# Relative-position attention: moving a tile's final sum behind the next tile's output on VectorE

## What was changed

On VectorE, `result` of the tile ahead and the copy of its residual follow `onat` and `values`. GpSimd takes its waits in the matching order. The turned output goes to bank psB instead of psD. TensorE waits for the final sum of an earlier tile before it writes a projected output; the first tile with one is unrolled.

```diff
@@ GpSimd
             with pool.Fori(1, TILES - 2) as t:
+                key_blocks(work5, "a5", t + 1)
                 root(t * 2 + (N5 + 1))
-                key_blocks(work5, "a5", t + 1)
                 root(t * 2 + (N5 + 2))
+            key_blocks(work5, "a5", TILES - 1)
             root(N5 + 2 * TILES - 3)
-            key_blocks(work5, "a5", TILES - 1)
@@ ScalarE
-            def attn_turned_out(pre, t):
+            def attn_turned_out(pre, t, ps):
                 act.wait_ge(sem(pre + "_oT_ps"), t + 1)
-                act.activation(oT[:, :, :], psD[:, 0:D].rearrange("p (c q) -> p c q", c=KC),
+                act.activation(oT[:, :, :], ps[:, 0:D].rearrange("p (c q) -> p c q", c=KC),
                                ACT.Copy).then_inc(sem(pre + "_oT"), 1)
...
-                attn_turned_out("a5", t)
+                attn_turned_out("a5", t, psB)
@@ VectorE
                 tt(w["s"], score, bc(mx[:, 0:H], 2, LQ), ALU.subtract).then_inc(sem("a5_s"), 1)
-                if before is not None:
-                    result(before, t * 2 + (N5 + (1 if left else 0)))
-                    ch(dve.tensor_copy(res5[0], res5[1]))
                 if left > 0:
                     keys(t + 1)
...
                 if left > 0:
                     values(t + 1)
+                if before is not None:
+                    result(before, t * 2 + (N5 + (1 if left else 0)))
+                    ch(dve.tensor_copy(res5[0], res5[1]))
+                if left > 0:
                     ch(tt(res5[1], xn[:], borow, ALU.add))
@@ TensorE
                 if before is not None:
+                    if first:
+                        pe.wait_ge(sem("a5_oT"), 1)
+                    else:
+                        pe.wait_ge(sem("a5_done"), before)
                     attn_result("a5", before, a5_w[:, 3])
...
-                attn_turned_out("a5", t)
+                attn_turned_out("a5", t, psB)
...
-            with pe.Fori(1, TILES - 1) as t:
+            tile(1, 0, True, first=True)
+            with pe.Fori(2, TILES - 1) as t:
                 tile(t, t - 1, True)
             tile(TILES - 1, TILES - 2, False)
+            pe.wait_ge(sem("a5_done"), TILES - 1)
             attn_result("a5", TILES - 1, a5_w[:, 3])
```

More of the change, by code:

```diff
@@ L739, in tile @@
                     values(t + 1)
-                attn_turned_out("a2", t)
+                attn_turned_out("a2", t, psD)
             act.wait_ge(sem("g_set"), 2)
@@ L1565, in attn_weighted, with attn_turned_out @@
                 ins.then_inc(sem(pre + "_o"), 1)
-            def attn_turned_out(pre, t):
+            def attn_turned_out(pre, t, bank):
                 pe.wait_ge(sem(pre + "_on"), t + 1)
                 for c in range(KC):
-                    ins = pe.transpose(psD[:, c * P:(c + 1) * P], onat[:, c * P:(c + 1) * P], ident[:])
+                    ins = pe.transpose(bank[:, c * P:(c + 1) * P], onat[:, c * P:(c + 1) * P], ident[:])
                 ins.then_inc(sem(pre + "_oT_ps"), 1)
@@ L1896, in corners, with tile @@
                 ins.then_inc(sem("a5_scores"), 1)
-            def tile(t, before, more):
+            def tile(t, before, more, first=False):
                 content(t)
```

## The computation

```python
q, k, v = (split_heads(h @ W + b) for W, b in ((Wq, bq), (Wk, bk), (Wv, bv)))   # 16 heads of 16
scores = einsum('bhqd,bhkd->bhqk', q, k) / scale
c2p = take_along_axis(einsum('bhqd,hpd->bhqp', q, pos_k), c2p_pos, -1)
p2c = swapaxes(take_along_axis(einsum('bhkd,hpd->bhkp', k, pos_k), p2c_pos, -1), -1, -2)
probs = softmax(scores + (c2p + p2c) / scale)
out = einsum('bhqk,bhkd->bhqd', probs, v) @ Wo + bo + h        # h = layernorm(x)
out = layernorm(out, eps=1e-7) * ln_scale + ln_bias
x = x + out
```

## Baseline

| what | value |
|---|---|
| median of 3 runs | 1606.75 us (1605.95 to 1607.76) |
| the profiled execution | 1608.21 us, span 1606.4 us |
| TensorE busy over the span | 1401.4 us, 87% |
| VectorE, ScalarE, GpSimd busy | 905.6, 712.5, 270.9 us |
| score subtractions of the eight tiles (L1329) start at | 1125.78, 1145.27, 1168.51, 1193.41, 1216.53, 1239.75, 1264.72, 1282.73 us |
| from first subtraction to second (no sum of a tile ahead) | 19.49 us |
| projection L1449 of 16 products, tiles that begin at 1216.53 and at 1239.75 | 2.02 and 3.76 us |
| granted TensorE clock, 1250 to 1259 and 1262 to 1268 us | 0.50 and 1.00 |
| VectorE makes the rows `xn` for the projection (L928), in the tile of 1239.75, at | 1252.81 us, for 0.41 us |

### One profiled run, no edit

How to read it: one execution, slowest core, us unless ns; L and a number is a source line. 1 busy time by engine, 2 the same in 40 slices (tenths; PEclk the granted TensorE clock), 3 DMA queues, 4 the chain that set the end, 5 groups by cost and what they waited for, 6 DMA issues and landing times.

```text
span 1606.4 us, 32770 instructions
## 1 busy us (share of the span) xinstructions
PE 1401.4 (87%) x13476; PEld 992.8 (62%) x13476; DVE 905.6 (56%) x1902; ACT 712.5 (44%) x1175; POOL 270.9 (17%) x256
## 2 busy tenths in 40 slices
PE   4597777799999999999999999996767549999998
PEld 2375555356656666666666666664434337888887
DVE  2243677465476767677777777763565662322222
ACT  1231222234266666666666666772222133334331
POOL 0001112000010101010101010101011044445552
PEclk9798888799999999999999999998778758999999
DMA  9991000100000000000000000004332202111110
GB/s 291 292 290 40 0 0 0 41 0 0 1 22 23 22 23 22 22 22 22 22 22 22 23 22 22 2 2 85 48 52 44 34 0 79 40 39 39 39 40 27
DMA packets 127088, 73.85 MB, mean 46 GB/s; under 512 B 75764, under 2 KB 122628, under 8 KB 126724
## 3 DMA queue, kind: packets, MB, share of 16 engines
q1 hardware_dynamic: 126980, 72.26, 16.4%
HBM read 66.48 MB, written 5.77 MB: 45 GB/s over the span
## 4 chain that ended last, share of the span: by engine, by line
PE 60%; issue 32%; DVE 3%; POOL 2%; ACT 2%; POOLq 0%; DMA 0%; SPq 0%; DVEq 0%; ACTq 0%
PE psS L1948 11%; PE psA L1728 8%; PE psS L1715 7%; PE psC L1742 6%; PE psD L1676 5%; PE psD L1683 5%; PE psB L1728 4%; PE psB L1670 2%; PE psB L1960 2%; PE psA L1960 1%; PE psC L1960 1%; PE psD L1960 1%; PE psB L1454 1%; PE psD L1454 1%; ACT arena L799 1%
## 5 line engine op out<-in xcount | busy, mean ns | idle before, releaser
L1177 DVE TENSOR_SCALAR_CACHE_REDUCE arena<-psS 128x1604 f32<-128x1604 f32 x128 | 234.1, 1829 | 160.3 <-PE psS L1715 160.3
L792 ACT ACTIVATE arena<-arena,least 128x1604 f32<-128x1604 f32 x128 | 209.0, 1633 | 29.3 <-DVE arena L1177 29.3
L1728 PEld LDWEIGHTS psA<-ident,arena 128*128 128x128 f32 x1024 | 114.6, 141 | 98.3 <-issue 68.6
L1728 PE MATMUL psA<-ident,arena 128*128 128x128 f32 x1024 | 162.6, 281 | 6.6 <-ACT arena L799 5.8
L1397 DVE TENSOR_TENSOR region<-region,psS 128x512 f32<-128x512 f32 x64 | 44.0, 688 | 146.3 <-POOL hid_low L625 95.5
L799 ACT ACTIVATE arena<-psA 128x512 f32<-128x512 f32 x128 | 76.5, 597 | 108.4 <-PE psA L1728 108.4
L1715 PE MATMUL psS<-relbuf,region 32*128 32x400 f32 (+1 forms) x1024 | 122.2, 546 | 0.6 <-ACT relbuf L780 0.6
L1742 PE MATMUL psC<-arena 128*32 128x128 f32 (+1 forms) x3328 | 115.5, 275 | 1.0 <-DVE cT L1201 1.0
L1728 PE MATMUL psB<-ident,arena 128*128 128x128 f32 (+1 forms) x640 | 112.6, 274 | 0.0
L1948 PE MATMUL psS<-x_high,w_high 128*128 128x512 f32 x256 | 100.9, 394 | 12.9 <-DVEq L1389 12.9
L513 POOL TENSOR_TENSOR rstd<-ve,mhalf 128x1 f32<-128x1 f32 x56 | 30.8, 550 | 457.0 <-DVE ve L923 418.5
(11 more groups left out here) (320 smaller groups left out, 2717.8 us busy)
## 6 DMA issues: line engine op xcount, KB each, us to landing
arena<-in_ctxT SPq DMA_DIRECT2D x8, 1601.0 KB, 8.2
arena<-in_ctx SPq DMA_DIRECT2D x16, 768.0 KB
region<-in_ctxT SPq DMA_DIRECT2D x16, 600.0 KB, 4.0
region<-in_L_ffn_w12T SPq DMA_DIRECT2D x16, 512.0 KB, 4.3
rel_scratch<-relbuf SPq DMA_DIRECT2D x18, 256.0 KB, 3.6
region<-in_L_ffn_w3T SPq DMA_DIRECT2D x8, 512.0 KB, 5.6
relbuf<-rel_scratch SPq DMA_DIRECT2D x64, 64.0 KB, 2.4
region<-in_ctxT SPq DMA_DIRECT2D x16, 200.5 KB, 2.5
```

The lines of the kernel that those rows point to most:

```text
L792: act.activation(p4[p % 2], p4[p % 2], ACT.Exp, bias=least4[:, p % 2:p % 2 + 1], scale=-1.0, accum_out=total4[:, j, p:p + 1]).then_inc(sem ...
L1177: ts(p4[p % 2].rearrange("p (r k) -> p r k", r=QTR), psS[:, :].rearrange("p (r k) -> p r k", r=QTR)[:, :, 0:WQ], -1.0, None, ALU.mult, ALU ...
L1728: ins = pe.transpose((psA, psB)[g % 2][0:KEYS4[k], i_ * P:(i_ + 1) * P], p4[p % 2][:, k * P:k * P + KEYS4[k]], ident[:])
```

## Expected

The prediction took each fifth-stage tile as a loop of VectorE, then TensorE and ScalarE, then VectorE, with TensorE's clock as the price. Its terms, -2.5 + 5 + 4.5 + 1 = 8 us, gave 1614 us, range 1603 to 1622.

## Measured

The kernel needs nearly the same time, 0.23% more.

| kernel | median us | spread |
|---|---|---|
| before | 1607.01 | 1605.95 to 1609.86, 8 runs |
| after | 1611.29 | 1610.15 to 1612.31, 8 runs |

The ratio is 1.0023, with a 95% interval of 1.0014 to 1.0032. The profiled execution of the changed kernel has a span of 1609.6 us, against 1606.4.

The account below looks back on a forecast made before the run.

Parts of the forecast that it names:

- Stretched operations undisturbed: Fifth stage, VectorE: two operations beside GpSimd's key blocks fall to about 0.42 us each, saving 1.4 us.
- one net saving of 2.5 us: Next tile's turn on TensorE at 13.8 instead of 14.35 us: 0.5 us saved in each of five tiles.
- The wait of 1.6 us for the weighted values: VectorE, before the output: an idle wait of 1.6 us that the final sum used to fill.
- rows at 13.2 against 13.1 us after the subtraction: Normalised rows on VectorE: ready 13.2 us after the score subtraction, against 13.1 before.
- turn 0.5 us earlier: TensorE turns the next tile's rows at 13.8 instead of 14.35 us after the subtraction, in five tiles.
- TensorE's idle time moves to just before the projection, which then runs at half clock in all five tiles: Projection on TensorE after the turn: 3.76 us at half clock against 2.02; 5 us more in all.
- Position and corner products at 4.5 us more, as they follow the slow projection: TensorE products after the projection: also at half clock, some 4.5 us more.
- The last tile about 1 us longer, as its result waits for the sum ahead: End of the fifth stage: the last tile loses about 1 us waiting for the preceding tile's final sum.
- The strongest way to the other side: Content products keep TensorE awake, every projection takes 2.02 us, two slow tiles mended: 1602 us; chance of faster 0.18.

## Afterwards

### Why the prediction was right, and where a term of it was wrong

The forecast was 1614 us, in a range of 1603 to 1622, and slower; the measured median is 1611.29 us against 1607.01, a ratio of 1.0023 (1.0014 to 1.0032). The forecast change was 8 us, the measured one 4.3: the signs and the mechanism held, one term was too large by 4.1 us, and one was right only as a sum.

The fifth block works eight tiles, 0 to 7. A tile is followed here from its score subtraction on VectorE to the next one. "The turn" is the moment at which TensorE transposes the normalised rows of the next tile; it then projects them in 16 products. The "output" is the weighted values divided by the sums, and the "final sum" is the normalisation and addition of the result of the tile ahead.

**The main cause: VectorE's new order gives up 17 us, and GpSimd's new order hides most of it.** With VectorE's order alone put back, the kernel took 1594.3 us. With GpSimd's order alone changed in the kernel before, it took 1597.4 us, against 1607.5 of the kernel before beside it. So the change joins a gain of 10 to 13 us with a loss of 17 us, and 4.3 us remain. The traces of the kernel with VectorE's old order put back and of the changed kernel say where the 17 are (the old order first; tile 0: 18.01 and 19.57 us; tiles 1 to 5: 110.32 and 122.32; tile 6: 15.60 and 16.23; tile 7: 16.77 and 19.51). In tile 0 no final sum stands, and its 1.6 us are not VectorE's order: the value products took 1.12 and 1.92 us there, so about 15 of the 17 us lie in tiles that the order touches. The 12.0 us of tiles 1 to 5 fall in two halves:

- 6.1 us lie behind the turn of the next tile's rows, where TensorE projects. TensorE stands idle for 3.4 to 5.2 us directly before that turn, and the 80 products of five projections take 18.6 us instead of 13.6. Filling the idle time with seven needless products a tile took 8.4 us off the changed kernel (1602.9 us), at unchanged VectorE order: the projections then took 11.1 us in all.
- 5.9 us lie ahead of that turn. VectorE has its reciprocal ready and waits 1.6 to 2.3 us a tile for the weighted values (9.1 us in five tiles), with the final sum still to do. When the final sum was put between reciprocal and output, key blocks and sums still in the lead, this wait was gone, tiles 1 to 5 took 109.7 us, and the kernel took 1598.0 us.

**Stretched operations undisturbed: right.** The forecast took 1.4 us a tile off, for two VectorE operations beside GpSimd's key blocks (1.12 and 1.15 us before) that would take 0.42 each. They take 0.41 and 0.43, and the rows come 1.43 us earlier with GpSimd's order alone. The forecast held this gain and what VectorE's order costs ahead of the turn in one net saving of 2.5 us; the runs parted them. The Trainium skill, page "SBUF — State Buffer", section "SBUF: two separate sides", says that VectorE and GpSimd share a pair of ports that one instruction holds alone; by that, the trace agrees: in one tile before, GpSimd's two key-block operations ran from 1242.77 to 1244.86 us and the two stretched ones from 1242.84 to 1245.14, while in the changed kernel a copy out of PSUM that began at 1240.87, beside key blocks until 1241.10, kept its 0.69 us (an overlap of only 0.23 us).

**The wait of 1.6 us for the weighted values, rows at 13.2 against 13.1 us after the subtraction, turn 0.5 us earlier: right.** Three tiles had a wait of 1.58 or 1.59 us, two had 2.03 and 2.33, where the value products took 1.48 and 1.87 us instead of 1.12. Rows came at 13.10 to 13.85 us. The turn came 2.67 us earlier in the sum of five tiles, against 2.5 forecast; single tiles gave 0.02 to 0.78 us.

**TensorE's idle time moves to just before the projection, which then runs at half clock in all five tiles: right.** The slow projections were put at 5 us; the five projections take 5.1 us more than before.

**Position and corner products at 4.5 us more, as they follow the slow projection: wrong, the term that failed.** They cost at most the 0.4 us that is left when the projections' 5.1 us are taken from the 5.54 us by which the stretch behind the turn grew. The reason can be read in the trace: by the position products the clock had mostly risen, as two groups of 16 that took 1.07 us each before became, in four of the five tiles, one group of 32 in 1.93 to 2.19 us, and the corner products took 1.04 to 1.07 us, against 1.07 before; and what was slow ahead of them, the output's own projection at 1.52 to 1.91 us in those tiles instead of 1.03 to 1.22, fell into time in which they had waited for ScalarE anyway (0.35 to 0.50 us between the two groups before, none in those four tiles now). Without this term the forecast sum is 3.5 us, which on the 1606.75 us of the kernel before is 1610.3; 1611.3 was measured.

**The last tile about 1 us longer, as its result waits for the sum ahead: the wait was right, its size too small, and the sum right by luck.** The last tile, 7, became 2.8 us longer, and tile 6, on which the forecast was silent, 1.8 us shorter. Tile 7's projected output goes to the bank that the final sum of tile 6 reads, and that sum now follows the output: TensorE stands for 2.96 us before it (0.47 before). With the old order in that tile alone, the kernel took 1608.2 us, 3.1 us less.

**The strongest way to the other side** was that content products would keep TensorE awake. They did not: in the five tiles with a projection behind them they took 3.38 to 3.68 us in four, with 3.4 to 3.7 us of idle time behind, and 1.94 us in the fifth, where an idle time of 5.15 us followed. Twelve needless products a tile did, with projections of 2.02 us in all five, but the stretches ahead of the turn grew by 9.1 us, and the kernel took 1609.0 us.

What stays open: why two or three of five projections are long with the old order (two with VectorE's order put back, three with GpSimd's order alone), and whether the bank or the added waits are worth any of the 3.1 us between those two kernels. Their traces show the difference at products that ran at another clock, and no idle time at the added waits while VectorE had its old order; no run parted the two.

### What to carry to other kernels

Where every loop of a kernel passes through one engine, and two pieces of its work may be swapped, put the piece that nobody waits for into the time in which this engine would wait itself, even if another result leaves later: an output that leaves 4 us sooner is worth nothing if the next tile's rows come no sooner. Look also at where the swap puts TensorE's idle time: directly before a block of products on the path it is dearer than before products with slack behind them. And when a change bundles two reorders, run each alone: here one was worth 10 us, and together they lost 4.

### What the runs showed of the hardware that was not expected

Adding work made the kernel faster: 35 needless products in all took 8.4 us off. TensorE's granted clock was then 0.92 over 1140 to 1265 us instead of 0.78 in the changed kernel. And the clock of one tile can't be read from its idle time alone: in that kernel three tiles had the same 1.93 us of idle time and the same 3.29 us of added work ahead of the turn; two of their projections took 2.02 us and one 3.06.
